# Layer-norm means and spreads made by ScalarE inside the mixture, for the stage that follows

**Trace summary.** The page is one execution under the profiler, slowest core; times in us unless marked ns, Lnnn a source line. Parts: engine busy times, 40 slices in busy tenths (PEclk is TensorE's granted clock), DMA queues, the critical chain, the costliest instruction groups (busy, mean ns, idle before and its releaser), DMA issues. The chain is left out here.

```text
span 3343.8 us, 52758 instructions
## 1 busy us (share of the span) xinstructions
PE 2896.5 (87%) x17952; PEld 1297.1 (39%) x17952; DVE 2164.3 (65%) x3644; ACT 2375.2 (71%) x3492; POOL 210.8 (6%) x177
## 2 busy tenths in 40 slices
PE   4788888899999578888989999969979756999996
PEld 2221221566776311111147666732237541111115
DVE  6677777677776767767767777769999861000004
ACT  5789789555444679999955554456635657999994
POOL 2000000100000310000010000010000010000002
PEclk8899899999999789999999999989989867999998
DMA  5445443000000444435300000000000014232320
GB/s 121 66 59 68 64 67 49 26 0 0 0 0 1 121 95 62 64 53 69 52 31 0 0 0 0 1 27 1 1 1 0 0 30 95 41 54 47 57 49 28
DMA packets 76709, 125.45 MB, mean 38 GB/s; under 512 B 12936, under 2 KB 28200, under 8 KB 75628
## 3 DMA queue, kind: packets, MB, share of 16 engines
q1 hardware_dynamic: 76492, 122.65, 21.6%
HBM read 87.49 MB, written 29.16 MB: 35 GB/s over the span
## 5 line engine op out<-in xcount | busy, mean ns | idle before, releaser
L1815 ACT ACTIVATE m_mix_hidden<-m_mix_up_ps 128x512 f32<-128x512 f32 x512 | 305.6, 597 | 294.2 <-PE m_mix_up_ps L1750 294.2
L1072 ACT ACTIVATE b_direct_probs<-b_direct_s_ps 128x1024 f32<-128x1024 f32 x512 | 473.7, 1094 | 19.2 <-PE b_direct_o_ps L984 12.0
L1758 PE MATMUL m_mix_down_ps<-m_w,m_mix_hidden 128*128 128x128 f32 x4096 | 474.8, 276 | 0.0
L1072 ACT ACTIVATE c_att_probs<-c_att_s_ps 128x1024 f32<-128x1024 f32 x512 | 470.2, 1220 | 4.4 <-PE c_att_o_ps L984 3.2
L1758 PEld LDWEIGHTS m_mix_down_ps<-m_w,m_mix_hidden 128*128 128x128 f32 x4096 | 467.2, 192 | 15.3 <-issue 15.3
L1072 ACT ACTIVATE a_direct_probs<-a_direct_s_ps 128x1024 f32<-128x1024 f32 (+10 forms) x512 | 432.1, 938 | 57.0 <-DVE a_direct_s_ps L1109 43.3
L1750 PE MATMUL m_mix_up_ps<-m_mix_ZT,m_w 128*128 128x512 f32 x1024 | 471.0, 618 | 0.0
L1109 DVE SCALAR_TENSOR_TENSOR a_direct_s_ps<-distance,slopes,a_direct_s_ps 128x512 f32<-128x512 f32 (+3 forms) x512 | 355.4, 732 | 116.5 <-PE a_direct_s_ps L964 105.1
L1106 DVE TENSOR_TENSOR b_direct_s_ps<-b_direct_s_ps,distance 128x512 f32<-128x512 f32 x512 | 335.9, 695 | 142.9 <-PE b_direct_s_ps L964 142.1
L1095 DVE COPY c_att_taken<-c_att_o_ps 128x512 f32<-128x512 f32 x32 | 22.1, 692 | 453.4 <-PE c_att_o_ps L984 453.4
L984 PE MATMUL b_direct_o_ps<-b_direct_probs,v_cols 128*32 128x512 f32 x2048 | 276.1, 612 | 14.2 <-DVE b_direct_taken L1095 13.2
(11 more groups left out here) (368 smaller groups left out, 3339.6 us busy)
## 6 DMA issues: line engine op xcount, KB each, us to landing
qk_parts<-b_qkv_parts SPq DMA_DIRECT2D x48, 256.0 KB, 3.3
qk_parts<-a_qkv_parts SPq DMA_DIRECT2D x24, 256.0 KB, 3.5
a_k_rows<-qk_parts SPq DMA_DIRECT2D x32, 192.0 KB
a_q_rows<-qk_parts SPq DMA_DIRECT2D x32, 192.0 KB
b_k_rows<-qk_parts SPq DMA_DIRECT2D x32, 192.0 KB
b_q_rows<-qk_parts SPq DMA_DIRECT2D x32, 192.0 KB
qk_parts<-c_split_parts SPq DMA_DIRECT2D x24, 256.0 KB, 3.0
c_k_rows<-qk_parts SPq DMA_DIRECT2D x32, 192.0 KB
```

The costliest lines, as they stand in the source:

```text
L1072: act.activation(probs[:, J % 2, j, lo:hi], s_ps[:, slot(hg, n), lo:hi], ACT.Exp).then_inc(exped, 1)
L1758: last = pe.matmul(down_ps[:, t % 2, e, :], hidden[:, e * HALVES + h, t * P:(t + 1) * P], w["w2"][:, e * HALVES + h, :], start=(h == 0), s ...
L1815: act.activation(hidden[:, f, :], up_ps[:, f % UP_BANKS, :], ACT.Silu).then_inc(silu_done, 1)
```

**Starting point.**

- median of 3 runs: 3351.36 us (3346.32 to 3351.9)
- profiled execution, own time: 3345.52 us
- its span in the trace: 3343.8 us
- PE busy: 2896.5 us (87%)
- ACT busy: 2375.2 us (71%)
- DVE busy: 2164.3 us (65%)
- POOL busy: 210.8 us (6%)
- SiLU of the mixtures (L1815), 512 times: 305.6 us busy, 294.2 us idle before them, released by PE
- last mixture chunk ends, decay attention's block begins: X written 1096.33 to 1097.59, first instruction 1098.46
- last mixture chunk ends, recurrence's block begins: X written 2198.77 to 2200.03, first instruction 2200.88

**Computes.**

```python
def _layernorm(x, axis=-1, eps=1e-05):
    m = jnp.mean(x, axis=axis, keepdims=True)
    v = jnp.var(x, axis=axis, keepdims=True)
    return (x - m) / jnp.sqrt(v + eps)

def _L0_ffn_ref(z, norm_w, w_macro, w_micro, w1, w2):      # the mixture
    for _ in range(LOOPS):                                 # LOOPS = 2
        x = _rmsnorm(z, norm_w).reshape(T, D)
        combine = _combine_weights(x, w_macro, w_micro)    # top 2 of 4 groups, top 1 of 2 experts
        h = silu(einsum('td,efd->tef', x, w1))
        y = einsum('tef,edf->ted', h, w2)
        z = z + einsum('ted,te->td', y, combine)
    return z
```

**Change tried.** During the second pass of a mixture, ScalarE makes the negative mean (a Copy with a scale and an accumulated sum) and the summed squared deviation (a Square with an accumulated sum) of the chunk finished two chunks before, and keeps them in two tiles that outlive the stage. It does so for 6 of the 8 chunks, that is 24 of the 32 tiles (three of the four batches); the loop of ScalarE is split for it. The next stage takes these, makes only the root for the three batches, and makes mean and spread for the fourth batch as before.

```diff
 def layer_norm(..., stats):
+        KNOWN = BATCH - 1
+        neg_mean, var = stats
 ...
-            for s, c in enumerate(cut):
-                link(dve.tensor_reduce(neg_mean[:, c], X[:, c, :], AX, ALU.add))
-                dve.tensor_scalar(neg_mean[:, c], neg_mean[:, c], -1.0 / D, None, ALU.mult).then_inc(mean_ready, 1)
-                if s >= 2:
-                    normalise_step(s - 2)
-            for s in range(STEPS - 2, STEPS):
+            c = cut[KNOWN]
+            link(dve.tensor_reduce(neg_mean[:, c], X[:, c, :], AX, ALU.add))
+            dve.tensor_scalar(neg_mean[:, c], neg_mean[:, c], -1.0 / D, None, ALU.mult).then_inc(mean_ready, 1)
+            for s in range(STEPS):
                 normalise_step(s)
 ...
-            for s, c in enumerate(cut):
-                act.wait_ge(mean_ready, s + 1)
-                for t in range(GROUP):
-                    (Square of tile t with the mean as bias, accumulated into var; then Sqrt)
+            act.wait_ge(step_done, 1)
+            for c in cut[:KNOWN]:
+                act.activation(std[:, c], var[:, c], ACT.Sqrt, bias=eps[:, 0:1], scale=1.0 / D).then_inc(std_ready, 1)
+            act.wait_ge(mean_ready, 1)
+            (Squares and Sqrt of cut[KNOWN] as before)

 def norm_and_project(..., stats=None):
+        KNOWN = (BATCH - 1) if stats else 0
             def mean(s):
+                if s < KNOWN:
+                    return
             def spread(s):
-                act.wait_ge(mean_ready, s + 1)
+                if s < KNOWN:
+                    act.wait_ge(step_done, 1)
+                    act.activation(std[:, cut[s]], var[:, cut[s]], ACT.Sqrt, bias=eps[:, 0:1],
+                                   scale=1.0 / D).then_inc(std_ready, 1)
+                    return
+                act.wait_ge(mean_ready, s - KNOWN + 1)

 def mixture(..., stats):
-                pool.tensor_tensor(x, x, Z[...], ALU.add)
+                pool.tensor_tensor(x, x, Z[...], ALU.add).then_inc(x_out, 1)
 ...
+            def statistics(m):
+                act.wait_ge(x_out, m + 1)
+                act.wait_ge(x_squared, m + 1)
+                for t in range(CT):
+                    at = bass.ds(m * CT + t, 1)
+                    last = act.activation(square[:, t, :], X[:, at, :].rearrange("p o d -> p (o d)"), ACT.Copy,
+                                          scale=-1.0 / D, accum_out=stats[0][:, at])
+                last.then_inc(x_means, 1)
+                act.wait_ge(x_means, m + 1)
+                for t in range(CT):
+                    at = bass.ds(m * CT + t, 1)
+                    last = act.activation(square[:, t, :], X[:, at, :].rearrange("p o d -> p (o d)"), ACT.Square,
+                                          bias=stats[0][:, at], accum_out=stats[1][:, at])
+                last.then_inc(x_squared, 1)
 ...
                 keep_turned(m, half)
+                if done is not None:
+                    statistics(done)
                 exponentials(m)
 ...
-            over_chunks(act, chunk)
+            with act.Fori(0, CHUNKS // 2 - 1) as i:
+                chunk(i * 2, 0, False, True)
+                chunk(i * 2 + 1, 1, False, True)
+            with act.Fori(CHUNKS // 2 - 1, CHUNKS // 2 + 1) as i:
+                chunk(i * 2, 0, False, False)
+                chunk(i * 2 + 1, 1, False, False)
+            with act.Fori(CHUNKS // 2 + 1, NC // 2 - 1) as i:
+                chunk(i * 2, 0, False, False, i * 2 - CHUNKS - 2)
+                chunk(i * 2 + 1, 1, False, False, i * 2 - CHUNKS - 1)
+            chunk(NC - 2, 0, False, False, NC - CHUNKS - 4)
+            chunk(NC - 1, 1, True, False)
+            statistics(NC - CHUNKS - 3)
```

More of the change, by code:

```diff
@@ L71, in over_mid, with layer_norm @@
     return ap.unsqueeze(1).to_broadcast([ap.shape[0], n, ap.shape[1]])
-def layer_norm(nc, tag, X, XN, XT, ident, fetch, shift_of_x):
+def layer_norm(nc, tag, X, XN, XT, ident, fetch, shift_of_x, stats):
     GROUP = 8
@@ L83, in layer_norm @@
         square = k.sb(f"{tag}_square", [P, GROUP, D])
-        neg_mean = k.sb(f"{tag}_neg_mean", [P, TILES])
-        var = k.sb(f"{tag}_var", [P, TILES])
+        KNOWN = BATCH - 1
+        neg_mean, var = stats
         std = k.sb(f"{tag}_std", [P, TILES])
@@ L123, in _ @@
         def _(act):
-            for s, c in enumerate(cut):
-                act.wait_ge(mean_ready, s + 1)
-                for t in range(GROUP):
[L127 to L133, removed]
+            act.wait_ge(step_done, 1)
+            for c in cut[:KNOWN]:
+                act.activation(std[:, c], var[:, c], ACT.Sqrt, bias=eps[:, 0:1], scale=1.0 / D).then_inc(std_ready, 1)
+            act.wait_ge(mean_ready, 1)
+            for t in range(GROUP):
+                n = GROUP * KNOWN + t
+                last = act.activation(square[:, t, :], X[:, n, :], ACT.Square, bias=neg_mean[:, n:n + 1],
+                                      accum_out=var[:, n:n + 1])
+            last.then_inc(squared, 1)
+            act.wait_ge(squared, 1)
+            act.activation(std[:, cut[KNOWN]], var[:, cut[KNOWN]], ACT.Sqrt, bias=eps[:, 0:1],
+                           scale=1.0 / D).then_inc(std_ready, 1)
             for s in range(STEPS):
@@ L176, in norm_and_project @@
 def norm_and_project(nc, tag, X, w, V, parts_dram, scale, head_of, ident, safe, wide, operands, fetch,
-                     damp=None, prepare=None):
+                     damp=None, prepare=None, stats=None):
     VERS = 1 if damp is None else 2
@@ L189, in norm_and_project @@
         square = kk.sb(f"{tag}_square", [P, TPB, D])
-        neg_mean = kk.sb(f"{tag}_neg_mean", [P, TILES])
-        var = kk.sb(f"{tag}_var", [P, TILES])
+        KNOWN = (BATCH - 1) if stats else 0
+        neg_mean, var = stats or [kk.sb(f"{tag}_{name}", [P, TILES]) for name in ("neg_mean", "var")]
         std = kk.sb(f"{tag}_std", [P, TILES])
@@ L385, in spread @@
                 last.then_inc(spread_done, 1)
-                act.wait_ge(spread_done, s + 1)
+                act.wait_ge(spread_done, s - KNOWN + 1)
                 act.activation(std[:, cut[s]], var[:, cut[s]], ACT.Sqrt, bias=eps[:, 0:1],
@@ L1300, in keep, with attention_layer @@
         sp.wait_ge(self.kept, 16 * 7)
-def attention_layer(nc, tag, X, w, ident, operands, head_of, fetch, attend_all, safe, damp=None, prepare=None):
+def attention_layer(nc, tag, X, w, ident, operands, head_of, fetch, attend_all, safe, damp=None, prepare=None,
+                    stats=None):
     with ExitStack() as stack:
@@ L1310, in attention_layer @@
         norm_and_project(nc, f"{tag}_qkv", X, w, V, operands.parts_dram, 1.0 / math.sqrt(HD), head_of, ident, safe,
-                         wide, operands, fetch, damp, prepare)
+                         wide, operands, fetch, damp, prepare, stats)
         joined = k.sb(f"{tag}_joined", [P, TOK])
@@ L1354, in alibi_attention, with decay_attention @@
         attention_layer(nc, tag, X, w, ident, operands, head_of, fetch, attend_all, SAFE_BAND_SCORE)
-def decay_attention(nc, tag, X, w, ident, parts_dram, const, head_of, fetch):
+def decay_attention(nc, tag, X, w, ident, parts_dram, const, head_of, fetch, stats):
     with ExitStack() as stack:
@@ L1387, in decay_attention @@
         attention_layer(nc, tag, X, w, ident, operands, head_of, fetch, attend_all, SAFE_SCORE, damp[:, :],
-                        make_tables)
+                        make_tables, stats)
 def centred_attention(nc, tag, X, ident, parts_dram, shift_dram, const, head_of):
@@ L1632, with mixture @@
 CHUNKS = TOK // CHUNK
-def mixture(nc, tag, X, Z, w, ident, fetch):
+def mixture(nc, tag, X, Z, w, ident, fetch, stats):
     UP_BANKS = 2
@@ L1695, in mixture @@
         before_set = k.sem(f"{tag}_before_set")
+        x_out = k.sem(f"{tag}_x_out")
+        x_means = k.sem(f"{tag}_x_means")
+        x_squared = k.sem(f"{tag}_x_squared")
         weights_in = k.sem(f"{tag}_weights_in")
@@ L1725, in _ @@
                 x = X[:, bass.ds(m * CT, CT), :]
-                pool.tensor_tensor(x, x, Z[:, bass.ds(m * CT + LOOPS * TILES, CT), :], ALU.add)
+                pool.tensor_tensor(x, x, Z[:, bass.ds(m * CT + LOOPS * TILES, CT), :], ALU.add).then_inc(x_out, 1)
         @block.tensor
@@ L1776, in _ @@
             act.sem_inc(zt_out, 1)
+            act.sem_inc(x_squared, 1)
             def spread_of_x(m):
@@ L1796, in keep_turned, with prepare @@
                                scale=w["norm"]).then_inc(zt_out, 1)
-            def prepare(m, half, more):
+            def statistics(m):
[12 more added lines that the diff above has]
+                last.then_inc(x_squared, 1)
+            def prepare(m, half, more, done=None):
                 root_of_square(m)
@@ L1809, in exponentials, with chunk @@
                 act.activation(warm[:, :], eps[:, 0:1], ACT.Silu)
-            def chunk(n, half, final, more):
+            def chunk(n, half, final, more, done=None):
                 act.wait_ge(down_done, n * CT + CT)
@@ L1816, in chunk @@
```

(16 more changed lines are left out.)

**Outcome.** Change in run time: -0.29%.

The changed kernel takes 3339.23 us (median of 8 runs, 3334.58 to 3345.13) against 3350.47 us for the kernel before in the same runs (3339.01 to 3356.88). The ratio is 0.9971 with a 95% interval of 0.996 to 0.9982: about 9.7 us less, between 6 and 13.

The account below looks back on a forecast made before the run. The prediction placed the gain at the head of two stages, where nothing else runs, with the new work filling ScalarE's waits in the mixtures: 5 + 6 - 1 = 10 us of 3351, thus 3341 us, range 3332 to 3350 us.

Parts of the forecast that it names:

- the attention's head: Start of the decay attention: only a table load and a root stay there, so everything behind comes about 5 us earlier.
- the fast-weight head: Start of the fast-weights stage: first reciprocal 4.8 us sooner, and the last copy there 6 us earlier.
- the new work: Copies and squares on ScalarE in the mixtures' second pass, set at 1 us of loss in the sum.
- all twelve: The 12 groups of copies and squares in both mixtures together, some 3.5 us each, counted to cost 0 to 3 us.
- strongest way to a slower kernel: Mixtures: groups cost ScalarE 11 us, pass both waits by about 2 us each, lose 24 us; 3364 us; slower by over 0.2%: 0.08.
- the removed third mean and spread: Decay attention, third batch: VectorE and TensorE set the pace there, so removing its mean and spread counts nothing.
- The further term: Fast-weights stage: later steps no longer wait for squares, up to 3 us more, unless GpSimd's additions take it back.
- only as a doubt: Fast-weights stage: GpSimd's additions, which wait for the weights, might take back the up to 3 us from later steps.

**Why the prediction was right.**

The forecast was 3341 us, faster by 10 us: 5 us at the attention's head and 6 us at the fast-weight head, less 1 us for the new work. The measured time is 3339.23 us, and the ratio gives 9.7 us, between 6 and 13. The way the time would fall was right; that the total came so close is in part luck, since each head gave 0.9 us less than counted, and the 1 us set against them for the new work shows in no timed run, though the runs leave a few us either way open.

The main cause is as forecast: in front of the first normalising step of two stages stood a mean on VectorE and eight squares on ScalarE while TensorE and GpSimd had nothing to do, and the change puts that work into ScalarE's waits inside the mixture. The trace shows it in numbers. From a block's first VectorE instruction to its first reciprocal took 6.38 us before and 1.63 us after in the decay attention, and 6.38 and 1.56 us in the fast-weight stage. What came behind was 4.1 us earlier in the one (first exponentials of scores 94.5, then 90.4 us after the start) and 5.1 us in the other (first projection 25.6, then 20.5 us). With the statistics used by one of the two stages alone, only that stage's head was shorter, 90.2 or 20.2 us, and the kernel took 3341.75 or 3341.84 us against 3349.07 us. With the statistics made but used by neither, it took 3349.39 us, and neither head was shorter than before (95.1 and 25.6 us).

Point by point. The statistics were counted at about 3.5 us a group and at 0 to 3 us for all twelve: a group took 3.0 us, the wait before the exponentials fell from 3.49 to 0.54 us, and nothing spilled into the wait before the next SiLU, which is 5.24 us in both. The prediction's strongest way to a slower kernel, a group that costs 11 us because of dynamic addresses and a split loop, did not show.

The attention's head was counted at 5 us and gave 4.1. The first reciprocal did come 4.75 us sooner. Behind it the first eight projections of TensorE took longer, before and after:

```profile
1110.51 5.09 PE L248 MATMUL b_qkv_qk_ps<-b_qkv_XT,b_qkv 128*128 128x512 f32 x8 [1.19 <-ACT b_qkv_XT L394]
```

```profile
1104.99 5.60 PE L248 MATMUL b_qkv_qk_ps<-b_qkv_XT,b_qkv 128*128 128x512 f32 x8 [1.19 <-ACT b_qkv_XT L401]
```

The granted clock of TensorE accounts for it. After the change it is 0.50, the lower of its two levels (1.2 of 2.4 GHz), until 1108.90 and 1.00 from there, so that about five of the eight projections run at the lower level; before, it is 0.51 until 1113.40, and about four do. TensorE had been idle for 10.06 us before its first transposition there, 14.78 us before the change. The first cast comes 12.4 us after the block's start instead of 16.8. That the removed third mean and spread would give nothing held: VectorE's first copy of results out of the second batch comes 17.0 us after that of the first batch, 16.6 us before the change, and VectorE waits 3.65 us for TensorE there, where before the change a mean stood and it waits 1.97 us.

The fast-weight head was counted at 6 us, with up to 3 us more unless GpSimd took it back; it gave 5.1. The first reciprocal gained 4.82 us as forecast. The further term, later steps that no longer wait for squares, rested on a wait that the trace before doesn't show: there VectorE went from one step to the next with no idle time before the second, third and fourth reciprocal. What slowed it was GpSimd, whose additions held its scaling of the fourth mean by 1.20 us and its last two steps by 2.02 us each, 5.2 us in all. After the change the first addition starts when the weights arrive, 8.0 us after the stage begins, and three of the four additions of 2.35 us fall beside VectorE's last two steps, which take 6.41 and 4.16 us instead of 2.14 us: 6.3 us. So behind the first reciprocal the head gained the 1.3 us of the fourth mean, now made ahead of it, and lost 1.05 us of that to GpSimd. Without the additions the same head took 14.1 us and the kernel 3331.25 us. The Trainium skill, "SBUF — State Buffer", section "Who interferes with whom", says that of a VectorE instruction in a mode that uses two ports and a GpSimd instruction, the one issued first holds the ports that they share for its whole length, and the other is fully blocked. The trace agrees with the blocking: the step with two additions beside it took 4.27 us longer, the two additions last 4.69 us, and the step ends with them (2208.48 and 2208.40). In which mode VectorE's instructions ran, no run here shows.

The two profiled executions differ by less than the heads explain, 4.8 us in span against 9.2 us. In the last stretch, from the last exponentials to the last addition, the execution of before took 65.5 us and the one after 68.2 us. Windows of the kernel after there (start and end, length, then busy us and instructions of TensorE, its weight loads, VectorE, ScalarE and GpSimd, then TensorE's granted clock, the share of DMA and its GB/s):

```profile
3297.00:3306.00 9.00, 9.00 (x81) 8.73 (x80) 5.62 (x16) 7.26 (x24) 3.10 (x2) 1.00 0.00 0
3307.00:3316.00 9.00, 9.00 (x39) 7.42 (x39) 3.94 (x9) 1.95 (x4) 0.00 (x0) 0.50 0.01 3
3318.00:3328.00 10.00, 10.00 (x79) 8.85 (x80) 3.25 (x5) 2.32 (x4) 0.00 (x0) 1.00 0.00 0
```

The first two windows are equally long and hold 81 matmuls at the granted clock 1.00 and 39 at 0.50, the lower level, to which it fell although TensorE was busy throughout the 9 us before. The matmuls of the two windows are not all alike; the 128x128 projections that both hold took 285 ns each in the first and 441 ns in the second. The kernel whose statistics nobody uses had the same long tail (68.2 us), and the kernel with the attention's head alone the short one (65.5 us). So the long tail goes with neither head; why an execution gets it was not tested. The rest of the difference lies in two other stretches: between the fast-weight head and the third attention the execution after took 2.8 us longer, in the second mixture 0.8 us, and 2.0 us came off elsewhere.

**What to carry to other kernels.**

A stage that starts behind a barrier has a head in which one engine works and the rest wait; work for that head which only needs data the stage before has finished can be put into that stage's waits, and the row of the idle time before an instruction says how much fits (here 3.0 us into 3.49). Count the gain from the first instruction that all the rest depends on, and then look at what runs beside the steps that come sooner: here GpSimd's additions held back 6.4 us of a head of 20.5. Before counting a wait as removed, look for it in the rows: the later steps of that head had none to lose. A saving of 0.3% is smaller than what one execution differs from the next (3339 to 3357 us for the kernel before), so read it by stretches of the trace, and let the timed runs only confirm the sum.

**What the runs showed of the hardware.**

VectorE's scalar operations on SBUF tiles stop for GpSimd's tensor additions almost one for one: 2.14 us for eight of 128x128 alone, 4.16 us beside one addition of 2.35 us, 6.41 us beside two. A scaling of 128x8 that takes 0.17 us took 1.37 us and ended with the addition beside it, while the reduction of 128x1024 that ran just before it, in part beside the same addition, took its usual 1.21 us. The prediction allowed for this only as a doubt; at 6.4 us it is more than the whole 5.1 us that this head gained.

A Square or a scaled Copy of 128x128 with an accumulated sum repeats every 0.39 or 0.29 us on ScalarE; the separate row that reads the accumulator (0.19 us) overlaps the next instruction, so four copies and four squares took 3.0 us with the hand-over between them. Neither made a table load necessary: the squares and copies ran with no load in front of them behind a root in the mixture's chunks (991.88) and behind SiLU at the mixture's end (1078.00).
